# Five block transposes replaced by round trips through DRAM in a fused attention, delta-net and attention kernel

## The diff under test

The five DVE transposes go. `pv`, `mix`, `vm`, `attn` and `maskw` are stored to DRAM by SP and loaded back in the layout that the next step wants (`pvT`, `mixT`, `v`, `aT`, `mk`); `vm` is stored and `v` and `attn` are moved in halves. The value mix works on 32-row tiles (four tokens times eight experts), so `bdv` has half the elements, and its 64 matmuls a turn of 128 rows become 64 of 32 rows, whose results go to two banks at a time. The steps of the attention turn are put in a new order. Sigmoids are computed from a tanh on ACT, 0.5 + 0.5 tanh(x / 2), with the halves folded into other scales, so that the reciprocals on DVE go. SP's program has its loops unrolled. The diff, cut to its core:

```diff
@@ -52,13 +53,13 @@
-BETWEEN = {0: ["v", "weights", "keep"], 1: ["xT", "aT"], 2: ["low", "gate", "pv0"], 3: [("qk", 0)],
-           4: [("qk", 2), "omix1"], 5: [("shift", 1), ("qk", 4)], 6: [("shift", 3), ("qk", 6)], 7: [("shift", 5), ("qk", 7), "vmix0"], 8: [("shift", 7)]}
-AFTER = {2: [("top", 0), "omix0", "pv1", ("top", 1), "sigmoids"], 3: [("top", 2), ("qk", 1)],
-         4: [("shift", 0), ("top", 3), "mix", "res", ("qk", 3)],
-         5: [("shift", 2), "pvT", ("qk", 5)], 6: [("shift", 4)],
-         7: [("shift", 6), "vmix1", "stats"], 8: ["vmix2", "mT", "vmix3", "normalize"]}
-STAGE_OF = {"weights": "output", "aT": "output", "res": "output", "keep": "attend", "v": "attend", "stats": "norm", "normalize": "norm"}
+BETWEEN = {0: ["store_mw", "weights", "load_aT", "load_mk", "xT", "keep"], 1: ["gate", "low", "pv0"], 2: ["pv1", "store_pv", "load_pvT", ("top", 1), ("qk", 1)],
+           3: [("shift", 0), "omix0", ("qk", 2)], 4: [("shift", 1), "omix1", ("qk", 3)], 5: [("shift", 2), "res", ("qk", 4)],
+           6: [("shift", 3), "vmix0", ("qk", 5)], 7: [("shift", 4), "vmix1", ("qk", 6)], 8: [("shift", 6)]}
+AFTER = {1: [("top", 0), ("qk", 0)], 2: [("top", 2)], 3: [("top", 3), "mix", "store_mix", "load_mixT"], 4: ["store_attn0"],
+         6: ["store_vm0"], 7: [("qk", 7), "store_vm1", "load_v0", ("shift", 5), "stats"], 8: [("shift", 7), "mT", "normalize", "load_v1", "store_attn1"]}
+STAGE_OF = {"weights": "output", "res": "output", "keep": "attend", "stats": "norm", "normalize": "norm", "store_mw": "output",
+            "load_aT": "output", "load_mk": "output", "store_attn0": "attend", "store_attn1": "attend"}
 STAGE_OF.update({f"omix{j}": "output" for j in range(2)})
 FFN_ORDER = []
 for k in range(9):
...
@@ -73,6 +74,9 @@
     name, c = what if isinstance(what, tuple) else (what, None)
     if what == "mT":
         FFN_BANKS[what] = [("mT", 2)]
+    elif name[0:4] == "vmix":
+        FFN_BANKS[what] = [(what + "a", 0), (what + "b", 1)]
     elif what in ("xT", "gate", "pv0", "pv1", "res") or name == "qk" or name[1:4] == "mix":
         FFN_BANKS[what] = [(f"qk{c}" if name == "qk" else what, side)]
...
+        mix = sb("mix", [P, NT, E, H])
+        mixT = sb("mixT", [P, NG, H])
+        pv = sb("pv", [P, NT, E, DH])
+        pvT = sb("pvT", [P, NG, DH])
         vm = sb("vm", [P, NL, DH])
...
@@ -260,11 +262,17 @@
         PT = sb("PT", [P, 4, NT, L])
         attn = sb("attn", [P, NT, H, DV1])
         rden = sb("rden", [P, NT * H])
-        maskw = sb("maskw", [P, E, NT * H])
-        maskT = sb("maskT", [P, E, NL])
+        maskw = sb("maskw", [P, NT, H, E])
+        mk = sb("mk", [P, NL, E])
         bdo = sb("bdo", [P, NL, 8, E])
         aT = sb("aT", [P, NL, DH])
-        yT = sb("yT", [P, NT, E // 2, NQ, NL])
+        yT = sb("yT", [P, E // 2, L])
+        pv_dram = nc.dram_tensor("pv_dram", (L, E, DH), F32, kind="Internal").ap()
+        mix_dram = nc.dram_tensor("mix_dram", (L, E, H), F32, kind="Internal").ap()
+        vm_dram = nc.dram_tensor("vm_dram", (L, H, DH), F32, kind="Internal").ap()
+        attn_dram = nc.dram_tensor("attn_dram", (L, H, DV1), F32, kind="Internal").ap()
+        mw_dram = nc.dram_tensor("mw_dram", (L, H, E), F32, kind="Internal").ap()
         convw = sb("convw", [P, 4])
...
+            def ffn_turn(phase):
+                def turn_of(jobs, i, norm, front, attend, output, part=None):
+                    f = None if front is None else front + phase * B
+                    a = None if attend is None else attend + phase * B
+                    r = None if output is None else output + phase * B
+                    def front_step(what):
+                        if what == "store_pv":
+                            all_moved(sp, jobs, ("pv0", "pv1"), i)
+                            sp.dma_start(pv_dram.rearrange("(n p) e d -> p n e d", p=P), pv[:, :, :, :]).then_inc(pv_stored, 16)
+                        elif what == "load_pvT":
+                            sp.wait_ge(pv_stored, 16 * f + 16)
+                            sp.dma_start(pvT[:, :, :], pv_dram.rearrange("(g a) e d -> (a e) g d", g=NG)).then_inc(pvT_loaded, 16)
+                        elif what == "store_mix":
+                            sp.wait_ge(mix_ready, f + 1)
+                            sp.dma_start(mix_dram.rearrange("(n p) e h -> p n e h", p=P), mix[:, :, :, :]).then_inc(mix_stored, 16)
+                        elif what == "load_mixT":
+                            sp.wait_ge(mix_stored, 16 * f + 16)
+                            sp.dma_start(mixT[:, :, :], mix_dram.rearrange("(g a) e h -> (a e) g h", g=NG)).then_inc(mixT_loaded, 16)
+                        elif what in ("store_vm0", "store_vm1"):
+                            j = int(what[8])
+                            all_moved(sp, jobs, (f"vmix{j}a", f"vmix{j}b"), i)
+                            sp.dma_start(vm_dram[P * j:P * j + P].rearrange("(l m) h d -> (m h) l d", m=8),
+                                         vm[:, NG * j:NG * j + NG, :]).then_inc(vm_stored, 16)
+                        elif what in ("load_v0", "load_v1"):
+                            half = int(what[6])
+                            if half == 0:
+                                sp.wait_ge(vm_stored, 32 * f + 32)
+                            if attend is not None:
+                                filled(sp, jobs, f"at{4 * half + 3}", i)
+                            for t in range(NT):
+                                of_half = slice(8 * half, 8 * half + 8)
+                                sp.dma_start(v[:, H * t + 8 * half:H * t + 8 * half + 8, 0:DH],
+                                             vm_dram[P * t:P * t + P, of_half, :]).then_inc(v_loaded[half], 16)
+                    def attend_step(what):
+                        if what in ("store_attn0", "store_attn1"):
+                            half = int(what[10])
+                            of_half = slice(8 * half, 8 * half + 8)
+                            all_moved(sp, jobs, [f"at{c}" for c in range(4 * half, 4 * half + 4)], i)
+                            sp.dma_start(attn_dram.rearrange("(n p) h d -> p n h d", p=P)[:, :, of_half, :],
+                                         attn[:, :, of_half, :]).then_inc(attn_stored, 16)
+                    def output_step(what):
+                        if what == "store_mw":
+                            sp.wait_ge(maskw_ready, r + 1)
+                            sp.dma_start(mw_dram.rearrange("(n p) h e -> p n h e", p=P), maskw[:, :, :, :]).then_inc(mw_stored, 16)
+                        elif what == "load_aT":
+                            sp.wait_ge(attn_stored, 32 * r + 32)
+                            sp.dma_start(aT[:, :, :], attn_dram.rearrange("(l m) h d -> (m h) l d", m=8)[:, :, 0:DH]).then_inc(aT_loaded, 16)
+                        elif what == "load_mk":
+                            sp.wait_ge(mw_stored, 16 * r + 16)
+                            sp.dma_start(mk[:, :, :], mw_dram.rearrange("(l m) h e -> (m h) l e", m=8)).then_inc(mk_loaded, 16)
+                    for stage, what in FFN_ORDER:
+                        if part is not None and what not in part:
+                            continue
+                        if stage == "front" and front is not None:
+                            front_step(what)
+                        elif stage == "attend" and attend is not None:
+                            attend_step(what)
+                        elif stage == "output" and output is not None:
+                            output_step(what)
+                return turn_of
+            def delta_turn(jobs, i, tag, inverse, scan, front, s, part=None):
+                pass
+            layer(sp, (ffn_turn(0), ffn_turn(1)), delta_turn, unrolled=True)
             cut = (B - 1) * NT
             moved(sp, ffn[1][3], "res", 0)
             sp.dma_start(out[0:B - 1].rearrange("b (n p) c -> p (b n) c", p=P), x[:, 0:cut, :]).then_inc(stored, 16)
...
@@ -621,17 +732,17 @@
                             pool.tensor_tensor(rstd[:, :], vare[:, :], neg_half16[:, 0:NT], ALU.pow).then_inc(rstd_ready, 1)
                         elif stage == "front" and front is not None:
                             if what == "mix":
-                                pool.wait_ge(mixT_ready, front + (phase * B + 1))
-                                for j in range(0, NL, 8):
+                                pool.wait_ge(mixT_loaded, 16 * (front + (phase * B + 1)))
+                                for j in range(0, NG, 8):
                                     pool.tensor_tensor(bdv[:, j:j + 8, :, :],
-                                                       mixT[:, :, j:j + 8].rearrange("p h l -> p l h").unsqueeze(2).to_broadcast([P, 8, 8, H]),
-                                                       own16[:, :].unsqueeze(1).unsqueeze(3).to_broadcast([P, 8, 8, H]),
+                                                       mixT[:, j:j + 8, :].unsqueeze(2).to_broadcast([P, 8, 4, H]),
```

(126 more changed lines are left out.)

58 lines of the change are left out of this document (26 added, 32 removed).

## The program it belongs to

```python
def ffn(x):                        # B=8, T=256, H=16 heads, DH=64, E=8 experts, K=2
    q = einsum('btc,hdc->bhtd', x, Wq);  k = einsum('btc,hdc->bhtd', x, Wk)
    w, sel = top_k(einsum('btc,hec->bthe', x, Ws), K)
    mix_v = einsum('bthk,bthke->bthe', sigmoid(w), one_hot(sel, E))
    proj_v = einsum('btc,edc->bted', x, Wv)
    v = einsum('bthe,bted->bhtd', mix_v, proj_v)
    probs = softmax(einsum('bhid,bhjd->bhij', q * DH ** -0.5, k))
    attn = einsum('bhij,bhjd->bihd', probs, v)
    _, sel_o = top_k(einsum('btc,hec->bthe', x, Wd), K)
    mask_o = one_hot(sel_o, E).sum(axis=3)
    return einsum('bthe,bthd,efd->bthf', mask_o, attn, Wo).sum(axis=2)
x = x + 0.5 * ffn(layernorm(x))
x = x + deltanet(layernorm(x))     # convolution, silu, chunked delta rule, gated norm
x = x + 0.5 * ffn(layernorm(x))
```

## Baseline

| what | value |
| --- | --- |
| time, median of 3 | 1230.8 us (1230.57 to 1232.8) |
| profiled execution, time / span | 1234.0 us / 1232.2 us |
| PE busy | 1011.6 us (82%) |
| DVE busy | 875.2 us (71%) |
| ACT busy | 459.6 us (37%) |
| POOL busy | 325.7 us (26%) |
| DMA moved | 5.74 MB in 9358 packets |

### One profiled run, no edit

How to read it: one execution, slowest core, us unless ns; L and a number is a source line. 1 busy time by engine, 2 the same in 40 slices (tenths; PEclk the granted TensorE clock), 3 DMA queues, 4 the chain that set the end, 5 groups by cost and what they waited for, 6 DMA issues and landing times.

```text
span 1232.2 us, 40320 instructions
## 1 busy us (share of the span) xinstructions
PE 1011.6 (82%) x16906; PEld 849.4 (69%) x16906; DVE 875.2 (71%) x1505; ACT 459.6 (37%) x976; POOL 325.7 (26%) x233
## 2 busy tenths in 40 slices
PE   5688888878789886788788988687978888797886
PEld 4577777767677784677676766576767777676776
DVE  6887777887787755677575666478878777887841
ACT  3244343434344341333232333153434434443432
POOL 5432323233232312111110113003333232333311
PEclk9688889998898886899796998699979988999987
DMA  3000000000000000000000000000000000000001
GB/s 99 1 2 2 2 1 0 0 0 0 0 0 1 2 3 1 2 3 3 3 3 3 2 3 2 1 2 2 2 1 0 0 0 0 0 0 1 2 2 36
DMA packets 9358, 5.74 MB, mean 5 GB/s; under 512 B 1953, under 2 KB 9249, under 8 KB 9249
## 3 DMA queue, kind: packets, MB, share of 16 engines
q1 hardware_dynamic: 8432, 3.69, 1.1%
q10 hardware_dynamic: 816, 0.39, 0.1%
HBM read 3.04 MB, written 1.05 MB: 3 GB/s over the span
## 4 chain that ended last, share of the span: by engine, by line
DVE 40%; PE 39%; issue 14%; ACT 4%; DVEq 1%; DMA 0%; POOL 0%; ACTq 0%
PE bank L1322 7%; DVE negm L867 7%; PE bank L1190 6%; DVE aT L898 5%; PE bank L1218 4%; PE bank L1239 4%; PE bank L1162 4%; DVE qkl L861 3%; DVE pvT L855 2%; DVE v L921 2%; DVE sig L845 2%; PE bank L1152 2%; ACT PT L979 1%; PE bank L1377 1%; PE bank L1392 1%
## 5 line engine op out<-in xcount | busy, mean ns | idle before, releaser
L626 POOL TENSOR_TENSOR bdv<-mixT,own 128x1024 f32<-128x1024 f32 x64 | 161.2, 2562 | 293.7 <-DVE mixT L851 293.6
L867 DVE TENSOR_REDUCE negm<-bank 128x2 f32<-128x512 f32 x256 | 165.0, 688 | 83.7 <-PE bank L1162 83.3
L979 ACT ACTIVATE PT<-bank 128x512 f32<-128x512 f32 x256 | 138.9, 595 | 138.1 <-PE bank L1178 138.1
L1190 PE MATMUL bank<-v,PT 128*64 128x65 f32 x4096 | 162.9, 239 | 21.6 <-DVE v L921 21.6
L1190 PEld LDWEIGHTS bank<-v,PT 128*64 128x64 f32 x4096 | 146.1, 151 | 44.8 <-issue 27.8
L633 POOL TENSOR_TENSOR bdo<-maskT,own 128x512 f32<-128x512 f32 x64 | 88.9, 1426 | 182.1 <-DVE maskT L896 182.1
L988 ACT ACTIVATE qkh<-bank 128x512 fp32r<-128x512 f32 x128 | 76.8, 600 | 137.4 <-PE bank L1154 136.5
L1162 PE MATMUL bank<-qkh 64*128 64x256 f32 x512 | 69.8, 354 | 68.5 <-DVE negm L867 68.5
L861 DVE TENSOR_TENSOR qkl<-bank,qkh 128x512 fp32r<-128x512 f32 x128 | 86.9, 685 | 29.9 <-ACT qkh L988 26.9
L1172 PE MATMUL bank<-qkh 64*128 64x256 f32 x512 | 90.6, 346 | 21.2 <-ACT PT L979 20.7
L1152 PE MATMUL bank<-xTh,WTh 128*128 128x256 f32 x256 | 93.5, 365 | 11.9 <-DVE x L903 10.6
(11 more groups left out here) (211 smaller groups left out, 2041.9 us busy)
## 6 DMA issues: line engine op xcount, KB each, us to landing
x<-L_attn_hidden_states SPq DMA_DIRECT2D x1, 896.0 KB, 7.8
out<-x SPq DMA_DIRECT2D x1, 896.0 KB, 4.2
bdv<-L_ffn_Wq SPq DMA_DIRECT2D x1, 512.0 KB, 4.5
bdv<-L_ffn_Wk SPq DMA_DIRECT2D x1, 512.0 KB, 6.3
bdv<-L_ffn_Wv ACTq DMA_DIRECT2D x1, 256.0 KB, 6.0
bdv<-L_ffn_Wo SPq DMA_DIRECT2D x1, 256.0 KB, 6.5
x<-L_attn_hidden_states SPq DMA_DIRECT2D x1, 128.0 KB, 2.7
out<-x SPq DMA_DIRECT2D x1, 128.0 KB, 1.8
```

The lines of the kernel that those rows point to most:

```text
L626: pool.tensor_tensor(bdv[:, j:j + 8, :, :], mixT[:, :, j:j + 8].rearrange("p h l -> p l h").unsqueeze(2).to_broadcast([P, 8, 8, H]), own16 ...
L867: dve.tensor_reduce(negm[:, :, shift_row(h)], bank[b][:, :].rearrange("p (n j) -> p n j", n=NT), X, ALU.max, negate=True).then_inc(free[b], 1)
L979: act.activation(PT[:, h % 4, :, :], o[:, :].rearrange("p (n t) -> p n t", n=NT), ACT.Exp, scale=DH ** -0.5).then_inc(freeing(f"ST{h}"), 1)
L1190: last = pe.matmul(o[half:half + DH, to], PT[:, h % 4, tj, P * t + half:P * t + half + DH], v[:, H * tj + h, :], start=(tj == 0), stop=(tj ...
```

## Measured

The edit saved 1.2% of the run time.

The changed kernel takes 1219.7 us (median), against 1234.2 us for the kernel before: a ratio of 0.988, with a 95% interval of 0.9855 to 0.9905. The forecast was 1172 us. The direction held, and about a quarter of the forecast gain came. The profiled execution's span is 1213.7 us, 18.5 us less than before.

A forecast was written before the change was run, and what follows sets the result against it. DVE and PE shared the bound, with PE to be left as it; 57 us from turns plus 8 to 10 from the delta stage, less 6 to 10 at phase ends, saves about 58: 1172 us, 1100 to 1250 (8 in 10).

The forecast's parts named there:

- DVE falls, and PE is left as the bound.: Attention turn: removing 14.9 us of transposes and a reciprocal leaves DVE about 28 us a turn, so PE bounds it.
- PE keeps its 44 us.: Attention turn: PE's busy time stays 44 us, less perhaps 1 us if the 32-row tiles overlap better.
- The turn is 44 us, the trips' waits and what remains of other gaps: 49.5 us.: Attention turn: falls from 53.6 to about 49.5 us, saving 57 us over 14 turns' worth.
- I give back 2 to 4 us a turn to the trips.: Last attention output's DRAM trip, before the first output mix: 22 us against 18 us of PE work, costing 2 to 4 us.
- The ends cost 6 to 10 us.: Ends of the two phases, where nothing covers the DRAM trips: they cost back 6 to 10 us.
- The delta stage loses 8 to 10 us.: Delta stage: one full and two half-width reciprocals go in each of 8 fronts, partly hidden, saving 8 to 10 us.

## Review

### Why the prediction was right in direction and wrong in size

The forecast was 1172 us; the kernel takes 1219.7 us, 0.988 of the time before. The direction and the engine that was relieved were right; two sizes in the sum were not, and the saving was 18.5 us in the profiled spans, where the sum had 58. The main cause: the starts and ends of the phases cost 32 us, not 6 to 10, which is some 24 of the missing 40 us. Of it 21 us are the ends', where nothing covers the trip of the attention output: with that trip alone undone they were 22 us shorter, and the kernel took 1199.6 us. The other 14 us are the turns': a turn was to lose 4.1 us and lost 3.1 (53.5 to 50.4 us on the mean of fourteen), because the new order gathers PE's waits at the end of the turn, after which TensorE runs at 1.2 GHz for part of the next one. With two steps of PE's order moved into those waits, and nothing else changed, the turn took 46.8 us and the kernel 1170.1 us.

- **"DVE falls, and PE is left as the bound."** Right. DVE went from 42.4 us busy in a 54 us turn to 28.4 us in one of 51.2 us, and its share of the chain of waits from 40% to 9%. With the transposes of the attention output and its mask alone put back on DVE, the turn grew by only 0.5 us. In the kernel before, a higher clock alone gave nothing: when idle matmuls there raised it from 0.90 to 0.96 in the first phase and from 0.92 to 0.94 in the second, its turn was 53.7 us, against 53.5. That fits DVE setting the turn there, and does not prove it. But not every busy microsecond of DVE was worth one. Taking only the reciprocals out of that kernel left its turn at 53.5 us; I had priced them at 1.75 us a turn.
- **"PE keeps its 44 us."** The number held (43.7 us in a steady turn). On the mean of the fourteen turns PE's busy time fell from 44.9 to 42.9 us. The value mix on 32-row tiles is busy 2.3 us a turn where it was 5.0, more than the 1 us that I allowed; 0.7 us went the other way, while the granted clock fell from 0.90 and 0.92 to 0.87.
- **"The turn is 44 us, the trips' waits and what remains of other gaps: 49.5 us."** This step failed. In a steady turn of 51.2 us PE waited 7.5 us, none of it for a transfer: for the copies of the value mix, for the maxima of the last heads (with the next sequence's statistics in between), and for their transpose. The lower clock behind these waits was no term of my sum. Thirty matmuls a turn that nobody reads, put into those waits, brought the clock from 0.87 to 0.99, the turn to 47.7 us and the kernel to 1176.4 us. Two real steps moved there (half of the output mix and the output projection), with nothing else changed, brought the clock to 0.95 and 0.96, the turn to 46.8 us and the kernel to 1170.1 us; PE's busy time, with the same matmuls, fell by 2.6 us a turn. So the forecast turn was there to be had; the order that came with the change gave it away.
- **"I give back 2 to 4 us a turn to the trips."** Wrong for the steady turn: no PE wait there is for a transfer. I had 22 us for the trip of the attention output against 18 us of PE work ahead of the first output mix; in one turn the trip took 15.9 us, and the mix began 19.0 us after the store's issue. A further 1 MB a turn, stored ahead of that load, lengthened the turn by 2 us. The count was good (22,000 pieces a turn), the price per piece a little high (26 ns, measured 19.4 ns).
- **"The ends cost 6 to 10 us."** Mis-sized, and the larger part of the miss. The two ends cost 8.0 and 12.9 us, and the two starts, which the sum had at nothing, 5.4 and 6.2 us. With only the output's trip back on DVE the kernel took 1199.6 us, and the two ends were 10 and 12 us shorter: 14.1 us of store, loads and block diagonal in a row against 4.2 us of transposes. I took the steady turn's cover to hold at the edges, where there is none. The longer starts are not explained: with idle matmuls there the first took 60.7 us, where the runs without took 61.5 to 64.5 us, and the second 19.3 in place of 19.8 us.
- **"The delta stage loses 8 to 10 us."** It fell from 251.0 to 245.8 us, and its lead-in by 2.7 us, but that the numbers meet is partly luck: the same code took 234.5 to 260.7 us in the profiles of the other runs. Better evidence is the kernel before with the new sigmoids alone, which took 0.992 of its time (0.988 to 0.997), some 9 us less, with its turn unchanged.

In the profiled spans the turns gave 43 us where I had 57. How the 43 us divide among the transposes of v, pv and mix, the tiles and the order was not separated.

On the clock, the Trainium skill ("TensorE: Matmul & The Clock Gate", the section on HAM oscillation) describes a loop whose waits make PE start each pass at the lower clock. The trace agrees on the pattern: PEclk is 0.50 from 211 to 216 us, where a turn starts, and 1.00 from 230 us, with 0.87 for the turn. The wait is of another kind here: seven short ones a turn, none above 2.2 us and none for a transfer.

On the trips, the Trainium skill ("DMA: Bandwidth & Descriptors", the table at its head) gives 512 bytes as the smallest transfer for full rate. The trace agrees: two stores of 512 KB landed 2.8 us after their issue in pieces of 2 KB (pv) and 3.8 us in pieces of 256 bytes (vm).

The best version undoes the output's trip, keeps the others and moves the two steps: 1137.0 us, 0.916 of the kernel before (0.912 to 0.920), with no idle matmuls.

### What to carry to other kernels

When an engine is relieved, look next at the order of the engine that now bounds: short waits collected in one place also cost clock afterwards, and independent work that is already there belongs in them. A trip through DRAM that a steady turn hides is paid in full at each start and end of the pipeline, so price the edges by the whole chain of store, load and what follows, and keep the on-chip way there if its engine is idle. A term of busy time is a gain only if something waits for it; taking out one small part alone tells.

### What the runs showed of the hardware that was not expected

Idle matmuls, put where TensorE waits, made a kernel faster: 1176.4 against 1219.7 us. Also, the delta stage, the same code in the changed kernel and its variants, took 302.3 to 330.8 us for its stretch in one profiled execution each, with a granted clock of 0.87 at the one and 0.80 at the other end. What happens before it may choose, but this was not tried by itself, and executions of one and the same kernel differ too (the kernel before took 1230.5 to 1250.9 us in twenty).

Two steps of the top-two search on DVE became slower in the changed kernel: the one of line 941 takes 0.69 us in four turns and 1.44 us in twelve (minimum, median, maximum in ns):

```profile
L941 DVE SCALAR_TENSOR_TENSOR gdif<-gsel,gdif x16: 691/1440/1445, 18.5 to 1115.1; 128x512 f32<-128x512 f32 x16
```

The twelve are those in which POOL had begun a step of bdo 0.62 to 0.64 us earlier; in the four POOL builds no bdo beside it. With the output's trip undone the two no longer overlap, and the step takes 0.69 us in every turn:

```profile
L924 DVE SCALAR_TENSOR_TENSOR gdif<-gsel,gdif x16: 691/692/693, 18.5 to 1109.2; 128x512 f32<-128x512 f32 x16
```

With two of PE's steps moved and all trips kept, DVE's step began first in six turns: it took 0.69 us there, and POOL's step, which takes 1.06 us at its shortest, took 1.29 to 1.47 us. In the four turns of that run in which POOL began first, DVE's took 1.44 us. So in these runs the step that began later waited. DVE had slack in the changed kernel, so this cost it no time that a run shows.
